# Deformable gather and recurrence on one core: 16 steps a tile without pauses, 137 steps of lag, some one-hots moved from ScalarE to VectorE

## What was changed

`phases` with its `rest` is replaced by `walk`. A tile has 16 slots of exactly 9 units (27 matmuls). Step t runs in slot t + 137 of the 1024 slots, counted over all tiles, so steps are tied to the blocks only by the lag of 8 tiles and 9 slots (`LAG`). The first 137 slots have no step, 887 have a gather and a step, and 137 steps remain, of which the first 9 carry the last tile's hops. Nothing stands between one block and the next. All tiles' hops run in the next tile, now in slots 1 and 3 to 8 (before: slots 5 and 7 to 13, or `rest`).

Each slot now has one one-hot part: near at even slots, far at odd ones. Of the far one-hots, `far_by_scalar` gives some to VectorE, which makes them with the same single comparison as the near ones: for groups 2, 3 and 4 (slots 4 to 9) in tiles that carry the full norm hops, for group 2 in the others. That is 4 of 16 in a pair of tiles. ScalarE then has neither distance nor Relu in those slots. `fold` waits before its first add and again before its second, each time for the one-hots up to that slot. SyncE's loops are written out; the bank borrowed for one gate product and two waits that went with it are gone.

```diff
-    SLOTS = 15
-    LEAD = TILE - IMG * SLOTS
+    SLOTS = 16
+    SHIFT = 9
+    LAG = IMG * SLOTS + SHIFT
     BLOCK = 16
...
-    def units_by(s):
-
-        return UNITS * (s + 1) // SLOTS
+    PER_SLOT = UNITS // SLOTS
 
     def triples_by(s):
 
-        return units_by(s) // PER_TRIPLE
-
-    def hots_by(q, s):
-
-        return RING + 2 + G * q + (s + 1) // 2 + 1
-
-    def hots_in(q, s):
-
-        first = 0 if s == 0 else s + 1
-        return [(G * q + 2 + n // 2, n % 2) for n in range(first, s + 2) if G * q + 2 + n // 2 < GROUPS]
-
-    def phases(slot, after, rest, step):
-
-        for j in range(TPI):
-            for b in range(IMG):
-                for s in range(SLOTS):
-                    slot(j, b, s, (j - 1) * TILE + b * SLOTS + s if j else None)
-                    if j or b:
-                        after(j, b - 1, s) if b else None
-            for s in range(LEAD):
-                rest(j, s, (j - 1) * TILE + IMG * SLOTS + s if j else None)
-        for at in range(TILE):
-            step((TPI - 1) * TILE + at)
+        return PER_SLOT * (s + 1) // PER_TRIPLE
+
+    def far_by_scalar(n):
+
+        q, i = divmod(n - 2, G)
+        return i not in ((2, 3, 4) if q % 2 == 0 else (2,))
+
+    far_count = [0]
+    for n in range(GROUPS):
+        far_count.append(far_count[-1] + far_by_scalar(n))
+
+    def fars(n):
+
+        return far_count[n + 1]
+
+    def nears(n):
+
+        return 2 * (n + 1) - far_count[n + 1]
+
+
+    def nears_by(q, s):
+
+        n = min(G * q + 2 + s // 2, GROUPS)
+        return nears(n - 1) + (0 if n == GROUPS else 1 + (s % 2 and not far_by_scalar(n)))
+
+    def walk(slot, hops, step):
+
+        for q in range(S.TILES):
+            for s in range(SLOTS):
+                t = SLOTS * q + s - LAG
+                slot(q, s, t if t >= 0 else None)
+                if q:
+                    hops(q - 1, s)
+        for s in range(SHIFT):
+            step(SLOTS * S.TILES + s - LAG)
+            hops(S.TILES - 1, s)
+        for t in range(SLOTS * S.TILES + SHIFT - LAG, TPI * TILE):
+            step(t)
...
-            with sp.Fori(0, TPI) as j:
-                with sp.Fori(0, IMG // 2) as p:
-                    for k in range(2):
-                        b = 2 * p + k
-                        q = IMG * j + b
-                        sp.wait_ge(s_gathered, START + TRI * (q + 1))
-                        sp.dma_start(table[k][:, :, :, :, :].rearrange("p c g e u -> p (c g e u)"),
-                                     image_windows[bass.ds(b, 1)].rearrange("o p d -> (o p) d")).then_inc(s_table[k], 16)
-                        sp.wait_ge(s_product, START + TRI * (q + 1))
-                        sp.dma_start(weight[k][:, :], image_weights[bass.ds(b, 1), bass.ds(j, 1)].rearrange("i j p s -> (i j p) s")).then_inc(s_weight[k], 16)
-                        for g in range(G):
-                            sp.wait_ge(s_hot, START + G * q + g + 1)
-                            sp.wait_ge(s_hot_far, START + G * q + g + 1)
-                            load_index(b, j, g)
+            for q in range(S.TILES):
+                j, b = divmod(q, IMG)
+                k = q % 2
+                sp.wait_ge(s_gathered, START + TRI * (q + 1))
+                sp.dma_start(table[k][:, :, :, :, :].rearrange("p c g e u -> p (c g e u)"), image_windows[b]).then_inc(s_table[k], 16)
+                sp.wait_ge(s_product, START + TRI * (q + 1))
+                sp.dma_start(weight[k][:, :], image_weights[b, j]).then_inc(s_weight[k], 16)
+                for g in range(G):
+                    n = G * q + g
+                    if n >= RING:
+                        sp.wait_ge(s_hot, START + nears(n - RING))
+                        sp.wait_ge(s_hot_far, START + fars(n - RING))
+                    row = image_cells[b, j:j + 1, g * TAPS * TILE:(g + 1) * TAPS * TILE]
+                    sp.dma_start(index[n % RING][:, :], row.broadcast_to([TILE, TAPS * TILE])).then_inc(s_index[n % RING], 16)
...
-                early = hots_by(q, 2 * g + 1) if g < G - 1 else hots_by(q + 1, 0)
-                paced = (q + 1) % IMG != 0
-                if paced or g < G - 1:
-                    pool.wait_ge(s_hot, START + min(early, RING + GROUPS))
+                pool.wait_ge(s_hot, START + nears_by(q, 2 * g + 1))
                 pool.wait_ge(s_product, START + AHEAD + TRIPLES * (n + 1))
                 pool.tensor_tensor(by[:, 0:4, :], by[:, 0:4, :], by[:, 4:8, :], ALU.add).then_inc(s_add, 1)
+                pool.wait_ge(s_hot, START + nears_by(q + g // (G - 1), (2 * g + 2) % SLOTS))
                 pool.wait_ge(s_add, START + 3 * n + 1)
...
-                    if j and b == 0 and u == (BANKS - 1) * PER_TRIPLE:
-                        pe.wait_ge(s_gx, START + NGX * j)
...
+            def hops(q, s):
+                if s == 3:
+                    turn(q)
+                if s == 4:
+                    project(q)
+                if q % 2:
+                    if s == 5:
+                        variance(q // 2)
+                    if s == 7:
+                        gate(q // 2, 0, CG)
+                        gate(q // 2, 1, 0)
+                    if s == 8:
+                        gate(q // 2, 2, 1)
 
...
+            def slot(q, s, t):
+                n = G * q + 2 + s // 2
                 if t is not None:
                     step(t)
-                for n, part in hots_in(IMG * j + b, s):
-                    if part:
+                if n < GROUPS and far_by_scalar(n):
+                    if s % 2:
                         one_hot(n)
                     else:
...
-                for n, part in hots_in(q, s):
-                    if part == 0:
-                        one_hot(n)
+                n = G * q + 2 + s // 2
+                if n < GROUPS and (s % 2 == 0 or not far_by_scalar(n)):
+                    one_hot(n, s % 2)
...
+            def hops(q, s):
                 if s == 1:
                     sum_window(q, 1)
-                if s == 5:
+                if s == 6 and q % 2:
                     normalise(q // 2)
 
```

More of the change, by code:

```diff
@@ L919, in gate @@
                     pe.wait_ge(s_v, START + pair + 1)
[L920 removed]
+                if n == 2:
                     pe.wait_ge(s_gx, START + NG * pair + 2)
[L922 to L935 removed]
@@ L963, in _ @@
             pe.wait_ge(s_zero, START + 3)
-            phases(slot, after, rest, step)
+            walk(slot, hops, step)
         @block.scalar
```

136 lines of the change are left out of this document (42 added, 94 removed).

## What the kernel has to compute

```python
samp = _bilinear_gather(xg, pxf, pyf, Hp, Wp).reshape(B, G, H, W, K2, GC)
out = jnp.sum(samp * maskg[..., None], axis=4)
out = out.transpose(0, 2, 3, 1, 4).reshape(B, H, W, C)
return out @ w_out + b_out
...
def step(carry, xs):                  # 1024 times, 8 images side by side
    i_t = jax.nn.sigmoid(xi_t + h @ V_i)
    g_t = jnp.tanh(xg_t + h @ V_c)
    o_t = jax.nn.sigmoid(xo_t + h @ V_o)
    c_new = h * c + i_t * g_t
    h_new = o_t * jnp.tanh(c_new)
    return ((h_new, c_new), h_new)
...
x = x + _L0_conv_ref(_ln_c(x), ...)
t = t + _L0_ffn_ref(_ln_t(t), ...)    # layer norm of the sum feeds the recurrence
```

## Baseline

| | |
|---|---|
| runs, median of 3 | 6542.77 us |
| profiled execution | 6526.39 us, span 6524.7 us |
| TensorE busy | 4741.0 us, 73% |
| VectorE, ScalarE, GpSimd busy | 3295.2, 2860.2, 2607.8 us |
| gather matmuls L893 | 27648, first at 820.7, last at 3575.3 us |
| recurrence matmuls L871 | 2048 (two passes a step), first at 1098.0, last at 3951.5 us |

### One profiled run, no edit

How to read it: one execution, slowest core, us unless ns; L and a number is a source line. 1 busy time by engine, 2 the same in 40 slices (tenths; PEclk the granted TensorE clock), 3 DMA queues, 4 the chain that set the end, 5 groups by cost and what they waited for, 6 DMA issues and landing times. The chain is left out here.

```text
span 6524.7 us, 124467 instructions
## 1 busy us (share of the span) xinstructions
PE 4741.0 (73%) x43504; PEld 4030.9 (62%) x43515; DVE 3295.2 (51%) x8703; ACT 2860.2 (44%) x6643; POOL 2607.8 (40%) x2967
## 2 busy tenths in 40 slices
PE   4666488999999999999999557773261656860856
PEld 2333288989999999989899553223230656330855
DVE  3445365656666665656566225559943334230212
ACT  2333266666666665666666213332250221240632
POOL 1344376656556565655565000013305234007034
PEclk8555599999999999999999558886685777995978
DMA  1111143323233232323332000000031222031222
GB/s 44 50 56 56 62 146 115 109 92 119 97 104 105 94 110 89 108 90 107 100 115 69 1 1 0 3 2 0 0 103 39 69 68 57 7 87 52 64 58 71
DMA packets 290006, 443.78 MB, mean 68 GB/s; under 512 B 41348, under 2 KB 186886, under 8 KB 281350
## 3 DMA queue, kind: packets, MB, share of 16 engines
q1 hardware_dynamic: 273158, 403.95, 19.4%
q0 software_dynamic: 16384, 33.59, 1.7%
HBM read 340.06 MB, written 97.39 MB: 67 GB/s over the span
## 5 line engine op out<-in xcount | busy, mean ns | idle before, releaser
L893 PE MATMUL bank<-dg_table,dg_one_hot 128*128 128x144 bf16 x27648 | 1912.3, 228 | 23.4 <-DVE dg_products L1092 12.7
L893 PEld LDWEIGHTS bank<-dg_table,dg_one_hot 128*128 128x128 bf16 x27648 | 1839.3, 101 | 41.6 <-DVE dg_products L1092 16.8
L830 POOL TENSOR_TENSOR dg_products<-dg_products 128x576 f32<-128x576 f32 x512 | 720.3, 1407 | 997.9 <-DVE dg_one_hot L1078 996.7
L1092 DVE TENSOR_TENSOR dg_products<-bank,dg_weight 128x432 f32<-128x432 f32 x1536 | 916.3, 600 | 114.8 <-POOL dg_folded L838 87.3
L1062 DVE TENSOR_TENSOR bank<-bank,dg_gate_c 128x8 f32<-128x8 f32 x1024 | 178.3, 174 | 1009.7 <-ACT bank L973 998.4
L1016 ACT ACTIVATE dg_cell_distance<-dg_index,dg_minus_cell 128x1152 bf16<-128x1152 bf16 x512 | 637.9, 1246 | 13.9 <-DMA dg_index<-cell_index 13.9
L1021 ACT ACTIVATE dg_one_hot<-dg_cell_distance 128x1152 bf16<-128x1152 bf16 x512 | 593.4, 1159 | 57.4 <-PE bank L893 50.1
L871 PE MATMUL bank<-dg_hidden,dg_v_w 128*128 128x8 f32 x2048 | 390.8, 263 | 270.3 <-DVE dg_hidden L1070 268.0
L871 PEld LDWEIGHTS bank<-dg_hidden,dg_v_w 128*128 128x128 f32 x2048 | 353.2, 213 | 316.2 <-DVE dg_hidden L1070 309.0
L975 ACT ACTIVATE dg_tanh_cell<-bank 128x8 f32<-128x8 f32 x1024 | 181.3, 177 | 621.2 <-DVE bank L1065 621.2
L832 POOL TENSOR_TENSOR dg_products<-dg_products 128x288 f32<-128x288 f32 x512 | 408.2, 797 | 40.2
(11 more groups left out here) (421 smaller groups left out, 8215.0 us busy)
## 6 DMA issues: line engine op xcount, KB each, us to landing
dg_index<-cell_index SPq DMA_DIRECT2D x512, 288.0 KB, 3.4
dg_table<-window_table SPq DMA_DIRECT2D x64, 1728.0 KB, 8.3
tap_weight<-df_weight SPq DMA_DIRECT2D x16, 1296.0 KB, 4.8
dg_weight<-tap_weight SPq DMA_DIRECT2D x64, 324.0 KB, 8.5
window_table<-df_windows SPq DMA_DIRECT2D x16, 864.0 KB, 3.5
ex_slot_inputs<-ex_slots_in SPq DMA_DIRECT2D x40, 256.0 KB, 3.3
ex_slots_in<-ex_slot_inputs SPq DMA_DIRECT2D x40, 256.0 KB
ex_slot_outputs<-ex_slots_out SPq DMA_DIRECT2D x40, 256.0 KB, 2.3
```

Of the source, the lines that this page charges most:

```text
L830: pool.tensor_tensor(by[:, 0:4, :], by[:, 0:4, :], by[:, 4:8, :], ALU.add).then_inc(s_add, 1)
L893: mm = pe.matmul(bank(tri)[:, at * UNIT:(at + 1) * UNIT], hot[n % HELD][c][:, tap * TILE:(tap + 1) * TILE], table[k][:, c, g, e, :], start ...
L1092: dve.tensor_tensor(prod[n % 2][:, m * PER_BANK:(m + 1) * PER_BANK, :].rearrange("p t (w c) -> p (t w) c", c=GC), bank(TRI * q + tri)[:, 0 ...
```

## On the chip

Change in run time: -2.3%.

| | before | after |
|---|---|---|
| median of 4 runs each | 6537.88 us (6532.22 to 6544.8) | 6383.43 us (6382.31 to 6387.88) |
| ratio, 95% interval | | 0.9765 [0.9748, 0.9781] |
| span of the profiled execution | 6524.7 us | 6380.6 us |
| first part (gather alone) | 277.3 | 267.7 (forecast 270) |
| middle part (gather and steps) | 2504.6 | 2336.2 (forecast 2330) |

The change makes the kernel 2.35% faster, 154 us by the medians; 153 were forecast. The three parts together went from 3133.3 to 2984.2 us, 149 less, and the rest of the span grew by 5 us. By the two profiled executions (6526.39 and 6382.31 us) the gain is thus 144 us, not 154. These are the windows of the changed kernel by the same columns as the earlier trace rows: the three parts, a tile without norm hops, a tile with them, and the slot of the first two gate products in that tile.

What follows compares the result with a forecast made beforehand. TensorE was taken to bound plain slots of the middle part, by a margin of 0.17 us. The parts sum to 270 + 2330 + 380 = 2980 us against 3133.3, so 6542.8 - 153 = 6390 us; range 6335 to 6455.

Steps and rivals of the forecast that it cites:

- Plain slots: Middle part: 887 slots at 2.32 us, 2057.8 us, set by TensorE; recurrence alone about 2.15, a margin of 0.17.
- rival C: Middle part: the recurrence takes over from TensorE; mild 2.38 us a slot, 6443, chance 0.06; full 6559, chance 0.03.
- The pauses: Middle part: seven pauses of 27.3 us (191 us) go, less the steps that now lie beside gathers.
- rival E: Middle part: pauses were not lost time, as their 56 steps and hops must run anyway; no change; chance 0.02.
- Window sums: Middle part: VectorE's two reductions a tile delay the recurrence, leaving 0.2 and 0.4 us after the margin, 33.2 us.
- Table loads: Middle part, pair hops: without the distance ahead of ScalarE's loads, a slot of 3.86 us, 1.54 over 2.32.
- Granted clock: Middle part: low clock behind the norm hops costs 0.9 x 27.7 = 25 us; bounds 0 and 70.
- Rival B: Middle part: half clock after every norm hop in its long form, 70 us in place of 25: 6435; chance 0.11.
- One-hots on VectorE: Far one-hots moved from ScalarE end before the recurrence wants VectorE: cost 0; without that cover 38 us; bounds 0 and 37.
- rival D: VectorE's one-hots meet GpSimd despite the waits, held folds stall products: 37 us and some 20, 6447; chance 0.05.
- First part: Gather alone, 137 slots: GpSimd's second add waits for VectorE, 3.8 us a group, 270 us against 277.3.
- Last part: Steps alone: 137 steps in place of 128, nine with hops about 28 us; 28 + 351.4 = 380 us.

Runs made afterwards that it cites:

- e5: Changed kernel with two of the three table pieces multiplied, 18 gather matmuls a slot instead of 27; one run: 6744.08 us.
- e1: Changed kernel with all far one-hots back on ScalarE, only the steady cadence and doubled wait kept: 6431.39 us, ratio 0.9854.
- e10: Kernel before the change, with five products that nobody reads behind seven steps of each of its seven pauses: 6560.78 us, ratio 1.0037.
- e6: Changed kernel with VectorE's window sums in four parts (slots 8, 10, 14 and 1) in place of two: 6324.94 us, ratio 0.9678.
- e3: Changed kernel without the two table loads, Ln and Exp replaced by Identity (normalisation left out): 6298.66 us, ratio 0.9643.
- e7: Changed kernel with VectorE's normalisation ahead of the near one-hot of the same slot instead of behind it: 6368.57 us, ratio 0.9743.
- e2: Changed kernel with six unread products on TensorE before the step of slot 7 in norm tiles, in its idle stretch: 6345.59 us, ratio 0.9715.
- e4: Changed kernel without GpSimd's second wait for VectorE's one-hot in the fold: 6391.6 us, ratio 0.9785.

## Afterwards

### Why the prediction was right

- **Plain slots, 2.32.** Right: no idle time before L877 in them (rival C would have shown it). The margin was smaller than read: e5 shows 2.23 to 2.26 for the recurrence beside a gather. What was left out of the 2.15 isn't known. A chain longer by 0.1 us a slot would have begun to cost.
- **The pauses.** Right: they went, and their 56 steps now cost the 0.64 each that they take beside a gather (rival E). The seven took 185.6 and not 191, since two are only 25 long, and each window holds the next block's first gather slot, which is not lost time; the forecast's sum for the middle part was built from slots and used neither number. e1 puts the whole cadence at 99 us. That low clock was most of the pauses' price is ruled out by the bound at e10, not by that run itself. No run brings the pauses back alone.
- **Window sums.** Predicted 0.6 us a tile, measured 0.27 + 0.20 + 0.06 = 0.53; e6 took these away.
- **Turn and projection.** Predicted 1.17 a tile, measured 0.20 + 0.98, of which 0.05 of the turn's slot went with the window sums (e6).
- **Table loads.** Predicted a slot of 3.86, measured 3.94. e1 shows what the distance ahead of them had cost, e3 that they are the cause.
- **Normalisation.** Predicted 0.3, measured 0.32 (3.68 less 2.32 and two gate products of 0.52); e7 takes 0.36 off.
- **Granted clock: the mis-sized term.** I took 0.9 x 27.7 = 25 us. Measured are 1.12 x 27 = 30 and 3 in the slot behind, from a low clock in 20 of 27 tiles, and e2 returns them. Rival B's condition (the low clock in most tiles) was thus met by three quarters, but its price was not: such a slot costs up to 1.67 us more (5.35 less 3.68), not the 2.52 of the long form before.
- **One-hots on VectorE.** Cost 0, as forecast: 518 ns in the middle part, and the slots that carry them take 2.32, so rival D didn't come. (The forecast's price without the cover, 111 x 0.33, is 37 and not 38.) e4 shows what guarded it: without the second wait they take 744 ns and the middle part 22.8 us more. The rule of the Trainium skill ("GPSIMD Engine Reference", Specifications) that GpSimd and VectorE contend for their shared interfaces agrees with this; which of its two conditions a one-hot meets, no row here shows.
- **First part.** Predicted 3.8 us a group and 270, measured 3.70 in the commonest group, 3.84 on average, and 267.7. That beside an add a one-hot would take 0.85 was too little: it takes 1.13 there, but it also starts sooner behind the add's start (926.66 against 926.06), so the second add still waits 0.40 where 0.35 was taken.
- **Last part.** Predicted 380, measured 380.3; the nine steps with hops take 27.9, where 28 were written down. Adding 0.7 us for a ninth step that takes 2.67 was right only because the pause's window of 27.32 also held a gather slot, which the nine steps don't have.

The misses are +6 in the middle part, -2 in the first, and +5 in the stages that the change doesn't touch: 9 us, so the profiled execution took 6382 where 6373 was forecast. That the median came out 7 us below its forecast, and that 154 stand beside 153, is luck: the 16 us between the median and the profiled execution before were spread of the runs, and after the change they are 1.

### What to carry to other kernels

A stretch in which only a latency-bound chain runs is worth its whole length less the time that the chain's own instructions take on the busiest engine, once that chain is hidden beside throughput work; price it by windows of both kinds of stretch. Then read the slots behind each remaining idle stretch of TensorE for their granted clock: products that nobody reads were worth 38 us in TensorE's idle time during the table loads and 82 in the last part, but cost time (e10) where they stand before work that is waited for. A wait that looks like pure loss in one part (11.6 us) can protect another (22.8 us), so it is best made conditional on the part.
